# Moving the copy of a block's row indices to the head of VectorE's iteration in a sorted mixture of experts

## The chip, the cores and the metric

One core of a Trainium2 chip runs the whole program in one launch. The metric is the device time of one execution in microseconds; the kernel before took 960.97 us (median of 3 runs, 960.18 to 963.61).

## The reference

The input `x` has 8 x 256 tokens of 128 numbers. Four sublayers are added to it in turn, each on a layer-normalised input: a cross attention to a context, a block of its own with latent attention and a mixture of experts (`L0_ffn`), a second cross attention, and a mixture of experts with capacity (`L1_ffn`). The change lies in the experts of `L0_ffn`, which are

```python
probs = softmax(t @ router_w)
vals, idx = top_k(probs, 2)
w = vals / sum(vals)
hid = silu(t @ w1[e]) * (t @ w3[e])
y = sum over the 2 chosen e of w_e * (hid @ w2[e])
```

with 8 experts, 2048 tokens, 128 features and 256 hidden units an expert.

## The kernel before

The five engines run queues of their own, in order, and meet through semaphores. The two choices of 2048 tokens are 4096 rows. They are sorted by expert into blocks of 128 rows (`P`), each block with rows of one expert only; the last block of an expert is filled up, so there are `BLOCKS` = 40 of them. `find_rows` (L1192 to L1220) leaves two tables on chip, `from_row` and `to_row`, with a column for each block: the row of `token_rows` that each of its 128 places reads, and the row of `block_out` that it writes. A place without a row reads row 0 and writes beyond the end, which is left out.

A block goes through these stages:

- VectorE, `find` (L1095 to L1101): copies the block's columns of the two tables to `in_from` and `out_to`, one element a partition. Ahead of that it waits until the gather (L1098) and the scatter (L1099) of the block eight before, which used the same two buffers, have landed.
- GpSimd, `fetch` (L600 to L607): an indirect DMA gathers the 128 rows with their weights into `block_in`.
- TensorE, `tokens` (L1674 to L1679): waits for the gather and transposes the block. ScalarE copies the result to SBUF (L822).
- TensorE, `up` (L1681 to L1688): one product with `w1` and `w3` of the block's expert side by side. The expert's number is a register that `load_expert` (L1665, L1666) reads from `block_ei`. ScalarE applies silu to one half (L828).
- VectorE, `hidden` (L1103 to L1108): multiplies the halves, the gated product (L1107). TensorE transposes it in `turn` (L1690 to L1697, the transposes at L1696), ScalarE copies that (L834).
- TensorE, `down` (L1699 to L1707): the product with `w2`, again with a number that was read for it.
- VectorE, `weigh` (L1110 to L1113): multiplies by the row's weight (L1112).
- GpSimd, `send` (L609 to L614): an indirect DMA scatters the result to `block_out`.

The stages are pipelined by hand. `run_blocks` (L199 to L212) is called once for each engine with pairs of a lag and a stage: in iteration b a stage with lag k works on block b - k, and the stages of one iteration run in the order of the pairs. So in iteration b GpSimd issues the gather of block b, then the scatter of block b - 6; TensorE reads the expert numbers, transposes block b - 2, transposes the product of block b - 5, and multiplies for blocks b - 6 and b - 3. The first `RING` = 8 iterations are written out, then a loop (L205) makes a turn for each eight blocks, four turns in all, and what is left over follows. There are 8 buffers each for the indices, the gathered rows and the results, and two for what lies between. When all scatters have landed, SP loads `block_out` back and VectorE adds it (L1125), and the second cross attention begins.

Of the kernel before, what the change touches and what calls it, by code (L numbers as in the profile page):

```python
# [198 lines left out]
def run_blocks(eng, *stages):  # L199

    for b in range(RING):
        for lag, what in stages:
            if b >= lag:
                what(Block(0, b - lag))
    with eng.Fori(0, BLOCKS // RING - 1) as r:  # L205
        for j in range(RING):
            for lag, what in stages:
                what(Block(r + 1, j - lag))
    for b in range(BLOCKS, BLOCKS + max(lag for lag, _ in stages)):
        for lag, what in stages:  # L210
            if b - lag < BLOCKS:
                what(Block(0, b - lag))  # L212


def program(nc, x, ctx_in, w_square, biases, g1, g2, w_down, w_qk, w_v, w_up, router, w1, w2, w3,
            gate_w, c_fc, c_proj, consts, rope_tables, head_masks, token_rows, block_out, out):

    with ExitStack() as stack:  # L218
# [833 lines left out]
        def experts_dve(dve, n):  # L1052
# [37 lines left out]
            dve.wait_ge(s["lg_sb"], 4)  # L1090
            gates(dve, n)
            (queues_dve if n else blocks_dve)(dve)

        def blocks_dve(dve):
            def find(b):  # L1095


                b.wait(dve, block_loaded[b.ring], 16 * b.turn)  # L1098
                b.wait(dve, block_sent[b.ring], 16 * b.turn)  # L1099
                for to, table in ((in_from, from_row), (out_to, to_row)):  # L1100
                    dve.tensor_copy(to[b.ring][:], table[:, bass.ds(b.idx, 1)]).then_inc(F["info"], 1)  # L1101

            def hidden(b):  # L1103
                dve.wait_ge(F["silu"], b.idx + 1)

                b.wait(dve, F["h_turned"], b.idx - 1)
                dve.tensor_tensor(block_h[b.par], block_s[b.par], ST[b.par][:, 0, 2 * P:4 * P], ALU.mult)\  # L1107
                    .then_inc(F["hid"], 1)  # L1108

            def weigh(b):  # L1110
                dve.wait_ge(F["down"], b.idx + 1)
                dve.tensor_scalar(block_y[b.ring], (OT, W[2])[b.par][:, 0:P], block_in[b.ring][:, D:ROW], None, ALU.mult)\  # L1112
                    .then_inc(F["y"], 1)  # L1113

            run_blocks(dve, (4, hidden), (6, weigh), (0, find))

            dve.wait_ge(merged, 4)
            for r in range(4):
                tiles = slice(4 * r, 4 * r + 4)
                back, before_it = back_in[r]  # L1120
                dve.wait_ge(back, before_it + 16 * CHOICES)
                for k in range(CHOICES):
                    if k:
                        dve.wait_ge(F["sum"], CHOICES * r + k)
                    dve.tensor_tensor(X[:, tiles, :], X[:, tiles, :], added[k][:, tiles, :], ALU.add).then_inc(F["sum"], 1)  # L1125
            dve.wait_ge(F["sum"], 4 * CHOICES)
# [723 lines left out]
```

## Time and profile before

| | us |
|---|---|
| median of 3 runs | 960.97 |
| lowest and highest run | 960.18, 963.61 |
| span of the profiled execution (the page gives no other time for it) | 961.0 |
| TensorE busy in it | 692.8 (72%) |
| VectorE busy | 536.2 (56%) |
| ScalarE busy | 381.5 (40%) |
| GpSimd busy | 333.8 (35%) |
| first gather to last scatter of the sorted blocks | 429.3 to 549.8 |

PE is TensorE, PEld its weight loads, DVE VectorE, ACT ScalarE, POOL GpSimd; a q behind the name means the engine's sequencer, which also does the register work. An instruction's idle time is that of its engine just ahead of it, with what ended it; "issue" means that the engine waited for nothing that the profile shows. PEclk is the granted clock of TensorE as a share of full speed. The landing of a DMA is counted from its issue.

### The profile page before, as it was taken

The page shows a single profiled execution, that of the slowest core. Times are in us where ns is not written, and L with a number is a line of the kernel's source. Part 1 is how long each engine was busy: PE and PEld are TensorE (multiplying, and loading weights), DVE is VectorE, ACT ScalarE, POOL GpSimd, SP SyncE. Part 2 cuts the span into 40 slices and gives each one's busy share as a digit, 9 for nine tenths or more (in the row PEclk, how much of TensorE's full clock was granted, in tenths as well). Part 3 has the DMA queues.
Part 4 walks back from the last instruction along what each step waited for, and adds up shares of the span by engine and source line. Part 5 has one row for each costly group of instructions (what it writes and reads, how often), then busy time and mean ns, then how long its engine had stood idle before and what let it go on. Part 6 is the DMA issues. An engine that isn't in the chain of part 4 may idle for free. (4 is left out here: it accounts for less than half of the span.)

```text
span 961.0 us, 18196 instructions
## 1 busy us (share of the span) xinstructions
PE 692.8 (72%) x6284; PEld 491.0 (51%) x6285; DVE 536.2 (56%) x1378; ACT 381.5 (40%) x664; POOL 333.8 (35%) x406
## 2 busy tenths in 40 slices
PE   2699999838999996417777516989898851498760
PEld 2577787626777774403444314656565440365540
DVE  4777777437777863672333236788887468021110
ACT  2265665513555654204333202566665520232210
POOL 2322111033222200335677513222221012678765
PEclk9999999955999999558999955899999955699875
DMA  6700000000000000051111130000000015222332
GB/s 200 240 7 8 6 0 2 2 1 1 2 2 0 1 2 1 23 68 38 44 48 45 25 101 6 7 13 6 0 1 1 2 44 89 44 36 33 42 26 19
DMA packets 36434, 29.70 MB, mean 31 GB/s; under 512 B 5431, under 2 KB 31370, under 8 KB 36372
## 3 DMA queue, kind: packets, MB, share of 16 engines
q1 hardware_dynamic: 26772, 19.37, 8.3%
q0 software_dynamic: 9600, 9.50, 6.2%
q8 instruction: 40, 0.66, 0.3%
q14 instruction: 22, 0.18, 0.1%
HBM read 19.37 MB, written 10.52 MB: 31 GB/s over the span
## 5 line engine op out<-in xcount | busy, mean ns | idle before, releaser
L971 DVE TENSOR_REDUCE row_max<-W 128x4 f32<-128x512 f32 (+1 forms) x320 | 205.4, 684 | 74.3 <-PE W L1464 54.9
L749 ACT ACTIVATE PT<-ST 128x768 f32<-128x768 f32 (+1 forms) x192 | 161.9, 879 | 84.1 <-PE ST L1496 56.3
L1461 PE MATMUL W<-KS,QS 96*128 96x256 bf16 (+1 forms) x768 | 135.5, 271 | 22.9 <-DVE KS L963 7.1
L1461 PEld LDWEIGHTS W<-KS,QS 96*128 96x128 bf16 x768 | 73.3, 102 | 63.0 <-issue 15.7
L1492 PE MATMUL ST<-QS,KS 128*128 128x256 bf16 x384 | 103.1, 280 | 2.5 <-DVE QS L990 2.1
L1515 PE MATMUL OT<-PT,VA 128*32 128x256 f32 (+1 forms) x1536 | 89.4, 350 | 1.0 <-ACT PT L749 1.0
L1464 PE MATMUL W<-const_b 128*128 128x128 bf16 x512 | 85.4, 228 | 0.0
L523 POOL TENSOR_TENSOR qk_s<-qk_s,qk_t 128x256 f32<-128x256 f32 (+1 forms) x16 | 15.9, 995 | 183.6 <-DVE qk_t L936 183.6
L646 POOL DMA_INDIRECT out<-w_sb,to_row x40 | 62.6, 1565 | 20.3 <-issue 10.4
L1443 PE MATMUL W<-const_b,parts 128*96 128x128 bf16 x640 | 57.8, 238 | 12.9 <-POOL parts L543 9.0
L507 POOL TENSOR_TENSOR rstd<-var_eps,half_neg 128x2 f32<-128x2 f32 x24 | 16.9, 705 | 138.5 <-DVE var_eps L898 138.5
L739 ACT ACTIVATE KS<-W,hmask 96x1024 bf16<-96x1024 bf16 (+1 forms) x64 | 53.0, 891 | 19.7 <-PE W L1443 19.5
L1443 PEld LDWEIGHTS W<-const_b,parts 128*96 128x96 bf16 x640 | 46.9, 135 | 25.4 <-DVE row_max L971 11.6
L1515 PEld LDWEIGHTS OT<-PT,VA 128*32 128x32 f32 x1536 | 40.2, 109 | 32.8 <-issue 7.5
L1496 PE MATMUL ST<-const_b 128*128 128x128 bf16 x256 | 56.6, 221 | 0.0
L1495 PE MATMUL ST<-QS,KS 128*128 128x128 bf16 x256 | 56.5, 221 | 0.0
L1494 PE MATMUL ST<-const_b 128*128 128x128 bf16 x256 | 56.5, 221 | 0.0
L1464 PEld LDWEIGHTS W<-const_b 128*128 128x128 bf16 x512 | 52.5, 103 | 0.3
L605 POOL DMA_INDIRECT PT<-token_rows,in_from x40 | 39.0, 974 | 32.5 <-DVE out_to L1101 23.4
L1139 DVE COPY yT<-OT 128x320 f32<-128x320 f32 x8 | 3.9, 492 | 78.2 <-issue 53.9
L533 POOL TENSOR_TENSOR rest<-qk_s,parts 128x256 f32<-128x256 f32 (+1 forms) x48 | 28.7, 619 | 52.0 <-ACT parts L719 52.0
L612 POOL DMA_INDIRECT block_out<-PT,out_to x40 | 40.5, 1012 | 15.6 <-issue 11.3
(248 smaller groups left out, 1428.0 us busy)
## 6 DMA issues: line engine op xcount, KB each, us to landing
token_rows<-rows SPq DMA_DIRECT2D x4, 1032.0 KB, 11.6
ctx<-in_ctx SPq DMA_DIRECT2D x16, 128.0 KB, 2.2
w_sb<-in_L_ffn_w SPq DMA_DIRECT2D x2, 1024.0 KB, 7.3
cf_sb<-in_L_ffn_c_fc SPq DMA_DIRECT2D x1, 2048.0 KB, 15.3
w_sb<-block_out SPq DMA_DIRECT2D x8, 256.0 KB, 4.6
out<-X SPq DMA_DIRECT2D x1, 1024.0 KB, 5.1
const_f<-const_c SPq DMA_DIRECT2D x1, 672.5 KB, 7.8
PT<-token_rows,in_from POOLq DMA_INDIRECT x40, 2.6
```

Of the source, the lines that this page charges most:

```text
L646: pool.indirect_dma_start(out.rearrange("b s d -> (b s) d"), bass.IndirectOffsetOnAxis(ap=to_row[:, n:n + 1], axis=0), y_tok[e % 2][:, q, ...
L739: last = act.activation(dst[:, 0:L.quad, j, :], bank, ACT.Copy, scale=hmask[0:MROW, col + j:col + j + 1])
L749: act.activation(PT[p % 4][:, :, 0:L.cols], ST[p % 2][:, :, 0:L.cols], ACT.Exp, scale=L.scale).then_inc(s["exp"], 1)
L971: dve.tensor_reduce(row_max[:, i, h:h + k], bank[:, 0:k * t].rearrange("p (h t) -> p h t", t=t), AX.X, ALU.max).then_inc(s["w_dve"], 1)
L1443: last = pe.transpose(bank[0:MROW, g * S + i * P:g * S + (i + 1) * P], parts[m.par][:, "QK".index(name), c:c + MROW], ident_b)
L1461: last = pe.matmul(bank[:, j * t:(j + 1) * t], QS[m.par][0:MROW, h // L.per_group, i * P:(i + 1) * P], KS[m.par][0:MROW, h, 0:t], start=Tr ...
L1464: last = pe.matmul(bank[:, j * t + i * P:j * t + (i + 1) * P], ident_b, masks[:, mask_of(L, i), :], start=False, stop=True)
L1492: last = pe.matmul(bank[:, 0:S], KS[b.par][:, h, 0:P], rhs, start=True, stop=not L.causal)
L1494: pe.matmul(bank[:, 0:P], ident_b, masks[:, 3 + mask_of(L, 0), :], start=False, stop=True)
L1495: pe.matmul(bank[:, S:S + P], KS[b.par][:, h, P:S], rhs[:, P:S], start=True, stop=False)
L1496: last = pe.matmul(bank[:, S:S + P], ident_b, masks[:, 3 + mask_of(L, 1), :], start=False, stop=True)
L1515: last = pe.matmul(OT[32 * g:32 * g + 32, (q // 2) * S + lo:(q // 2 + 1) * S], VA[b.par][:, j, h, :], PT[(h // 2) % 4][:, h % 2, src:src + ...
```

## The change

In VectorE's call of `run_blocks`, `find` is the first stage of an iteration and no longer the last. It keeps its lag of 0: it works on the same block in the same iteration, ahead of the gated product of block b - 4 and the weighting of block b - 6. Its two waits (L1098, L1099) move with it. Nothing else differs.

```diff
-            run_blocks(dve, (4, hidden), (6, weigh), (0, find))
+            run_blocks(dve, (0, find), (4, hidden), (6, weigh))
```

## Rows read from the trace of the kernel before

**Rows 1.** One stretch: us; busy PE, PEld, DVE, ACT, POOL; PEclk; DMA; GB/s.
```profile
472.40:494.20 21.80, 16.80 (x72) 9.07 (x72) 7.23 (x32) 8.25 (x24) 15.92 (x16) 1.00 0.18 47
```

**Rows 2.** What L1679 and L605 waited for, whole span: us, times.
```profile
  DMA PT<-token_rows,in_from: 30.9, 33
...
  DVE out_to L1101: 23.4, 12
```

**Rows 3.** Timeline, two blocks: start us, us, engine, line, operation, [idle before <-releaser].
```profile
502.35 0.30 PE L1679 MATMUL W<-const_f,PT 128*128 128x128 f32 x1 [0.57 <-DMA PT<-token_rows,in_from]
...
503.43 1.02 POOL L612 DMA_INDIRECT block_out<-PT,out_to  x1 [0.30 <-issue]
503.54 0.35 DVE L1112 TENSOR_SCALAR PT<-OT,PT 128x128 f32<-128x128 f32 x1 [0.90 <-PE OT L1705]
503.87 0.14 DVE L1101 COPY out_to<-to_row 128x1 int32 x1
...
504.83 0.97 POOL L605 DMA_INDIRECT PT<-token_rows,in_from  x1 [0.38 <-issue]
...
504.86 0.30 PE L1679 MATMUL W<-const_f,PT 128*128 128x128 f32 x1 [0.40 <-DMA PT<-token_rows,in_from]
504.91 0.42 DVE L1107 TENSOR_TENSOR TT<-TT,ST 128x256 f32<-128x256 f32 x1 [0.90 <-ACT TT L828]
...
506.06 0.35 DVE L1112 TENSOR_SCALAR PT<-W,PT 128x128 f32<-128x128 f32 x1 [0.72 <-PE W L1705]
...
507.43 0.97 POOL L605 DMA_INDIRECT PT<-token_rows,in_from  x1 [0.31 <-issue]
...
507.50 0.30 PE L1679 MATMUL W<-const_f,PT 128*128 128x128 f32 x1 [0.53 <-DMA PT<-token_rows,in_from]
...
507.65 0.41 PE L1696 MATMUL ST<-const_f,TT 128*128 128x128 f32 x2
```

**Rows 4.** Landing: all gathers; gathers from 518 to 530; all scatters.
```profile
DMA to landing us min/median/max: 2.5/2.6/4.0
...
DMA to landing us min/median/max: 2.6/3.5/3.6
...
DMA to landing us min/median/max: 2.1/2.3/2.5
```

**Rows 5.** TensorE's sequencer (ns min/median/max, starts), and its transpositions at a loop's turn.
```profile
L1666 PEldq TENSOR_LOAD <-block_ei x80: 296/302/493, 432.3 to 545.8; - x80
...
L205 PEldq COMPARE_BRANCH  x4: 76/210/217, 467.0 to 535.0; - x4
...
L1666 PEldq SEQ_ASSERT  x1: 18/18/18, 507.2 to 507.2; - x1
...
L1666 PEldq SEQ_ASSERT  x1: 18/18/18, 513.1 to 513.1; - x1
...
L1666 PEldq SEQ_ASSERT  x1: 18/18/18, 516.1 to 516.1; - x1
...
510.21 0.30 PE L1679 MATMUL W<-const_f,PT 128*128 128x128 f32 x1 [0.62 <-DMA PT<-token_rows,in_from]
...
513.36 0.30 PE L1679 MATMUL W<-const_f,PT 128*128 128x128 f32 x1 [1.04 <-DMA PT<-token_rows,in_from]
...
516.27 0.30 PE L1679 MATMUL W<-const_f,PT 128*128 128x128 f32 x1 [0.55 <-issue]
```

**Rows 6.** Timeline of the start and the end of the blocks.
```profile
437.90 0.94 POOL L605 DMA_INDIRECT PT<-token_rows,in_from  x1 [3.60 <-DVE out_to L1101]
...
440.62 0.30 PE L1679 MATMUL W<-const_f,PT 128*128 128x128 f32 x1 [1.13 <-DMA PT<-token_rows,in_from]
442.93 0.30 PE L1679 MATMUL W<-const_f,PT 128*128 128x128 f32 x1 [0.30 <-issue]
445.85 0.30 PE L1679 MATMUL W<-const_f,PT 128*128 128x128 f32 x1 [0.90 <-DMA PT<-token_rows,in_from]
...
540.11 0.30 PE L1679 MATMUL W<-const_f,PT 128*128 128x128 f32 x1 [0.64 <-DMA PT<-token_rows,in_from]
```

## The prediction

> **What bounds the kernel now.** The stretches by engine come first: in the sorted expert blocks no engine is full. In the undisturbed stretch TensorE is busy 16.80 us of 21.80 and GpSimd 15.92 [rows 1]. So something waits in a ring, and the waits say which: TensorE's transposition of a block's tokens (L1679) waits 30.9 us in 33 waits for the gather, and GpSimd's gather (L605) 23.4 us in 12 waits for VectorE's copies of the row indices (L1101) [rows 2]. The timeline of two blocks shows the ring [rows 3]: transposition at 502.35, weighting (L1112) at 503.54 (1.19 later), out_to copied by 504.01 (another 0.47), the gather starts at 504.83 (0.82 after the copy), and the transposition two blocks on starts at 507.50 (2.67 after the gather, whose median landing is 2.6 [rows 4]). That is 5.15 us for two blocks, 2.58 a block.
>
> Two queues stand close by. GpSimd issues one gather and one scatter a block, 0.97 + 1.02 us with 0.30 ahead of each [rows 3]: 2.59. TensorE's own sequencer reads two expert numbers a block out of SBUF, 0.30 us each [rows 5]; in one undisturbed block the assert on the second stands at 507.2. Where no wait is named, the transposition starts 0.17 after that assert (516.1, 516.27), so here it could start at 507.37, where it started at 507.50: 2.51 us from the one at 504.86. At the end of each eight blocks it is slower: 510.21 to 513.36 is 3.15, of which at most 0.1 was a wait for the gather, since the assert stands at 513.1; 513.36 to 516.27 is 2.91, where the row names no wait but issue [rows 5]. I take 3.12 and 2.93, to allow for that 0.1 and for some spread of the other four turns.
>
> So why are the blocks not at 2.6? From block 6's transposition at 445.85 to block 39's at 540.11 there are 33 intervals in 94.26 us [rows 6], 2.86 each. A late gather goes into the ring whole: landings reach 4.0, and in the stretch near the end their median is 3.5 [rows 4], which makes the ring 5.15 + 0.9 = 6.05, 3.03 a block. So does the slow turn of the loop.
>
> **The change part by part.** The same 40 pairs of copies are issued, and nothing else on any queue: gather and scatter keep their order on GpSimd, SP is not touched. What moves is the place of the pair on VectorE, past the product (L1107) and the weighting (L1112) of its iteration.
>
> *What is removed.* The gather no longer follows the weighting of its own iteration. The ring is then: transposition, weighting (1.19 + 0.35), 0.82 to GpSimd (taken from copy to gather, the same pair of engines), the scatter 1.02, 0.30, the next gather, 2.67 to a transposition three blocks on: 6.35, or 2.12 a block. With landings of 3.5 it is 2.42, with 4.0 2.58. The late gathers then fit in.
>
> *What is added.* L1098 and L1099 now stand at the head of the iteration. The gather of eight blocks ago is long in. The scatter is not: the one issued at 503.43 lands 2.3 later [rows 4], at 505.73, and the copies that need it would now be due as soon as the weighting ends, 503.89. VectorE waits there about 1.8 us, with L1107 and L1112 queued behind it. How long after a landing the pair is done, no row shows: at least the 0.14 of a copy, at most 0.82, the hand-over from VectorE to GpSimd [rows 3]; I take 0.4, nearer to the copies, since a transposition starts 0.07 after its gather's landing (2.67 against 2.6). So: until 506.1. The product, at 504.91 today, starts 1.2 late and ends at 506.5; the transpose L1696 that needs it is at 507.65 [rows 3], so 1.1 is left. The weighting, at 506.06 today, ends at 506.9; GpSimd can have it 0.82 later, 507.7, and its scatter follows the gather of 507.43 at 508.70: 1.0 is left. GpSimd gets the indices at 506.1 + 0.82 = 506.95 for a gather at 507.43. So the new wait is covered while GpSimd keeps its pace. If that cover goes, the wait closes a ring of its own: landing 2.3, 0.4, 0.82, gather 0.97, 0.30 to the scatter two blocks on, 4.79 for two blocks, 2.40 a block. It stays under 2.59 up to a landing of 2.7, and the longest row is 2.5 [rows 4]; with 0.82 in place of 0.4 it is 2.61.
>
> *What is late next.* With rings of 2.12 and 2.40, the queues are left: TensorE's 24 normal intervals at 2.51, four into a new turn of the loop at 3.12, five behind them at 2.93, in sum 60.2 + 12.5 + 14.7 = 87.4; GpSimd's 33 at 2.59 are 85.5. TensorE's sum is the longer, so 94.26 becomes 87.4: **6.9 us**. If the queues cannot even each other out, every normal interval takes GpSimd's 2.59: 89.3, 5.0 us. If the loop's turns hide, GpSimd's 85.5: 8.8 us. I take TensorE's, since a block has about 1 us to spare against 0.3 to 0.6 that it has to make up.
>
> *The turn of the loop.* Its compare and branch lasts 0.21 on TensorE's queue (median) [rows 5], a part of the 0.6 by which 3.12 exceeds 2.51. The Trainium skill (Advanced Engine Details and Errata, Control Flow Timing) gives about 108 ns for a compare-and-branch; by it four turns would be 0.4 us shorter. The row decides, and the sum holds its intervals as measured.
>
> *The fill.* Index pair 4 now goes ahead of the first product. Gather 4, at 437.90 today, had GpSimd idle for 3.60 ahead of it [rows 6], so it can be at about 434.6. Block 4's transposition at 440.62 had waited 1.13 on that gather; the next block's shows an idle of 0.30 with no wait [rows 6]. So TensorE starts 0.83 sooner, and block 5, which waited for nothing, passes that on: **0.8 us**; bounds 0 (if it is lost behind ScalarE) and 1.4 (with part of block 6's 0.90).
>
> *The end.* After block 39's transposition there are no gathers; the rest of the stage is as before, and all behind it starts as much sooner.
>
> Sum: 6.9 + 0.8 = 7.7 off the span of 961.0, which is 0.03 above the median of the runs: **953.3**. Bounds from the parts: 5.0 + 0 gives 956.0, 8.8 + 1.4 gives 950.8.
>
> **The rivals.** *GpSimd alone is the bound* (the turns of the loop hide): 8.8 + 0.8, 951.4. For it: no row shows how much of a turn GpSimd would see, against it stands the 2.91 with no wait named [rows 5].
>
> *Nothing is gained*: the scatter's landing, waited for at the head, gives a ring as long as today's mean. (L + 2.49) / 2 = 2.86 needs L = 3.2. Or the change does not do what it says, because GpSimd was bound by its own queue and the copies only look like the releaser: about 961. Against both: the longest scatter landing is 2.5, and the 23.4 us of waits stand on the copies.
>
> *Slower*: the scatter lands as late as the late gathers, 3.5, once it follows a gather more closely. The ring is (3.5 + 2.49) / 2 = 3.0, and 33 times 0.14 more is 4.6; at 4.0, the longest landing in rows 4, it is 3.25 and 12.9. The middle, 8.7, less the fill's 0.8, gives 968.9. It decides from L = 3.2. The Trainium skill (DMA: Bandwidth & Descriptors, Anatomy of one DMA) speaks for this: the wait for the write's receipt is most of a DMA's fixed time, surprisingly long when HBM is written, and the scatter writes HBM. The trace does not agree here: 2.3 for the scatter, 2.6 for the gather [rows 4].
>
> **How the numbers follow.** TensorE's queue 0.66, GpSimd's 0.14, nothing gained 0.13, slower 0.07. The forecast's own range is 951 to 956. The range goes from 950.5 (the lower bound less a little) to 958.0: it holds the first two cases and takes some of the third, for the unknown 0.4 behind the landing, which counts 33 times. A measurement here tells about 0.5%, 4.8 us, from no change: faster is below 956.2, which leaves 0.02 of the forecast to "same". Faster 0.78, same 0.15, slower 0.07.
>
> **What would show it.** Gathers waiting for the copies only in the fill (3 or 4 waits), and the copies themselves waiting 1 to 2 us for the scatter. TensorE's L1679 waiting less for gathers, more on issue; blocks at 2.6 near the end too, where they now take 3.0. Wrong if VectorE's wait passes on to L1696 or to the scatter, if scatters land above 2.7, or if blocks stay above 2.75.

## The result and the profile after

The changed kernel takes 953.91 us (median of 4 runs, 951.98 to 955.42) against 961.61 for the kernel before (4 runs, 960.18 to 963.61): a ratio of 0.9917 [0.9892, 0.9942], 7.7 us less. The profiled execution has a span of 953.6 (run time 955.38), against 961.0.

First the sorted blocks themselves, cut at rows that both timelines have:

| us | before | after | less |
|---|---|---|---|
| first gather to block 6's transposition (the fill) | 16.54 | 14.80 | 1.74 |
| 33 intervals, block 6 to block 39 | 94.26 | 87.69 | 6.57 |
| block 39's transposition to the last scatter's issue | 8.75 | 8.76 | 0 |
| first gather to last scatter | 119.55 | 111.25 | 8.30 |

The rest of the 7.4 between the two spans lies outside the blocks: the first gather starts 1.61 later (430.92 for 429.31), and behind the last scatter there is 0.71 less. In the profiles of kernels that change nothing there, the first gather stands anywhere from 427.7 to 430.9, and the stretch behind the last scatter takes 408.1 to 412.1, so a difference of a few us between two profiles is read from the block stage alone.

Busy time of the engines in eight gathers' time, in the columns of [rows 1]:

```profile
469.09:489.89 20.80, 16.28 (x71) 8.64 (x70) 7.84 (x32) 8.25 (x24) 15.92 (x16) 1.00 0.19 49
```

GpSimd's 15.92 us for eight pairs of DMAs is the same as before, to the hundredth; only the idle time about it has shrunk, 5.88 to 4.88. The granted clock is at its higher level in both (1.00).

Instructions and waits of the lines L605 (gather), L1679 (transposition), L612 (scatter) and L1101 (copies), whole span, us and times:

```profile
  DVE out_to L1101: 10.2, 3
  issue: 8.5, 28
  DVE PT L1112: 3.5, 9
...
DMA to landing us min/median/max: 2.4/2.6/3.7
...
  issue: 68.7, 66
  DMA PT<-token_rows,in_from: 11.3, 10
...
DMA to landing us min/median/max: 2.1/2.3/3.9
...
  DMA block_out<-PT,out_to: 35.9, 32
```

The gather waits for the copies 3 times, where it did 12 times [rows 2], and these three are in the fill (a fourth, named otherwise by the trace, is shown below). The transposition waits for the gather 10 times, 11.3 us, where it was 33 times, 30.9 us; it waits on issue now. The copies have a wait of their own: 32 times, 35.9 us, for the scatter.

The timeline of two blocks in the steady part:

```profile
494.00 0.15 DVE L1101 COPY in_from<-from_row 128x1 int32 x1 [0.78 <-DMA block_out<-PT,out_to]
494.10 0.15 DVE L1101 COPY out_to<-to_row 128x1 int32 x1
494.11 1.02 POOL L612 DMA_INDIRECT block_out<-PT,out_to  x1 [0.30 <-issue]
494.28 0.42 DVE L1107 TENSOR_TENSOR TT<-TT,ST 128x256 f32<-128x256 f32 x1
494.36 0.30 PE L1679 MATMUL W<-const_f,PT 128*128 128x128 f32 x1 [0.62 <-issue]
...
494.51 0.41 PE L1696 MATMUL ST<-const_f,TT 128*128 128x128 f32 x2
...
495.43 0.97 POOL L605 DMA_INDIRECT PT<-token_rows,in_from  x1 [0.30 <-issue]
...
495.56 0.35 DVE L1112 TENSOR_SCALAR PT<-OT,PT 128x128 f32<-128x128 f32 x1 [0.86 <-PE OT L1705]
...
496.63 0.15 DVE L1101 COPY in_from<-from_row 128x1 int32 x1 [0.71 <-DMA block_out<-PT,out_to]
496.73 0.15 DVE L1101 COPY out_to<-to_row 128x1 int32 x1
...
496.75 0.30 PE L1679 MATMUL W<-const_f,PT 128*128 128x128 f32 x1 [0.37 <-issue]
...
496.80 1.01 POOL L612 DMA_INDIRECT block_out<-PT,out_to  x1 [0.40 <-issue]
```

The scatter of 494.11 lands 2.3 later, at about 496.41, and the copies that waited for it are done at 496.88, 0.47 behind the landing. The weighting that used to stand ahead of them ends at 495.91, so the two are apart now. GpSimd shows next to nothing but the 0.30 that it leaves ahead of any DMA. In the timeline of GpSimd alone this goes on for long stretches:

```profile
463.89 0.97 POOL L605 DMA_INDIRECT PT<-token_rows,in_from  x1 [0.30 <-issue]
...
487.29 0.97 POOL L605 DMA_INDIRECT PT<-token_rows,in_from  x1 [0.31 <-DVE PT L1112]
488.57 1.02 POOL L612 DMA_INDIRECT block_out<-PT,out_to  x1 [0.30 <-issue]
489.89 0.97 POOL L605 DMA_INDIRECT PT<-token_rows,in_from  x1 [0.30 <-issue]
491.51 1.02 POOL L612 DMA_INDIRECT block_out<-PT,out_to  x1 [0.65 <-DVE out_to L1101]
492.83 0.98 POOL L605 DMA_INDIRECT PT<-token_rows,in_from  x1 [0.30 <-issue]
```

From 463.89 to 489.89 there are ten intervals of 2.60: its queue is full. A releaser named ahead of a gap of 0.30 is nothing, as the gap is there without one too. Then comes a gap of 0.65. Its row names the copies, but by the kernel the scatter waits for the weighting of its block, and that ended at 490.62, 0.89 ahead of the scatter; the copies ended only 0.22 ahead of it. Four scatters behind the last gather, which wait for nothing else, start 0.85 to 0.89 behind their weighting (533.36 to 539.58). So this is a turn of TensorE's loop, whose transpositions stand at 485.65, 488.75 and 491.67 (3.10 and 2.92): through a later weighting it reaches GpSimd as 0.35 more.

The place where the slower rival would have shown itself occurs once:

```profile
456.60 1.02 POOL L612 DMA_INDIRECT block_out<-PT,out_to  x1 [0.31 <-issue]
...
460.22 0.15 DVE L1101 COPY in_from<-from_row 128x1 int32 x1 [2.39 <-DMA block_out<-PT,out_to]
460.33 0.15 DVE L1101 COPY out_to<-to_row 128x1 int32 x1
...
460.77 0.34 DVE L1112 TENSOR_SCALAR PT<-W,PT 128x128 f32<-128x128 f32 x1
...
461.29 0.97 POOL L605 DMA_INDIRECT PT<-token_rows,in_from  x1 [1.07 <-DVE PT L1112]
```

This scatter took 3.4 to land. The copies waited 2.39 and were done at 460.48, and the gather that reads them started 0.81 later, the hand-over from VectorE to GpSimd that the prediction took (0.82): 0.77 lost (1.07 less 0.30). The row names the weighting (L1112), but that ended only 0.18 ahead of the gather, and by the kernel the gather waits for the copies and for the weighting of the block eight before, which is long done. So the loss is the prediction's ring of the added wait: scatter, landing, copies, gather.

### The profile page after: what moved, and what is told of

Its sections match the earlier page's. It is cut to its first block and busy times, and to the rows that moved or that the text cites. A ratio compares the mean times of both kernels' runs of the same rounds, so it can differ in the third digit from the quotient of the medians.

```text
span 953.6 us, 18196 instructions
## 1 busy us (share of the span) xinstructions
PE 692.1 (73%) x6284; PEld 491.6 (52%) x6285; DVE 539.4 (57%) x1378; ACT 381.5 (40%) x664; POOL 333.9 (35%) x406
## 5 line engine op out<-in xcount | busy, mean ns | idle before, releaser
L605 POOL DMA_INDIRECT PT<-token_rows,in_from x40 | 39.0, 976 | 22.2 <-DVE out_to L1101 10.2
L612 POOL DMA_INDIRECT block_out<-PT,out_to x40 | 40.5, 1012 | 17.5 <-issue 10.9
```

## The experiments

Each edit is made to the changed kernel unless it says otherwise. Ratios are to the kernel before on the same chip. All stage times are differences of rows of the timelines, cut as in the table above.

| run | fill | 33 intervals | first gather to last scatter | median us | ratio |
|---|---|---|---|---|---|
| before | 16.54 | 94.26 | 119.55 | 961.61 | |
| after | 14.80 | 87.69 | 111.25 | 953.91 | 0.9917 [0.9892, 0.9942] |
| after_again | 14.74 | 87.43 | 110.93 | 952.59 | 0.9936 [0.9917, 0.9956] |
| split_copies | 14.64 | 87.33 | 110.72 | 953.27 | 0.9934 [0.9917, 0.9951] |
| wait_one_scatter_more | 14.90 | 161.14 | 185.87 | 1027.58, one run | |
| copies_between | 16.23 | 88.10 | 113.09 | 955.41 | 0.9957 [0.9941, 0.9974] |
| fill_old | 16.27 | 88.81 | 113.84 | 956.26 | 0.9955 [0.9939, 0.9972] |
| spread_before | 16.31 | 89.99 | 115.07 | 957.62 | 0.9972 [0.9958, 0.9986] |
| spread_after | 14.92 | 87.68 | 111.35 | 952.73 | 0.9925 [0.9902, 0.9949] |
| one_number_before | 16.35 | 92.36 | 116.81 | 958.56 | 0.9989 [0.9974, 1.0005] |
| one_number_after | 13.74 | 88.46 | 110.30 | 952.91 | 0.9932 [0.9915, 0.9948] |
| half_scatters | 14.85 | 86.85 | 109.17 | 955.46 | 0.9958 [0.9942, 0.9973] |
| half_scatters_one_number | 13.25 | 81.27 | 101.18 | 946.60 | 0.9864 [0.9842, 0.9887] |
| kept_numbers_split | 13.34 | 87.63 | 109.13 | 948.90 | 0.9888 [0.9871, 0.9905] |

The runs with half of the scatters have no scatter of block 39, so theirs ends a block earlier; and they fill `block_out` beforehand, which lies outside the blocks, so of them only the first two columns are read.

### Again, and with the new wait moved away

The changed kernel once more, unedited:

> The changed kernel itself, timed beside the three others of this call. Theory: the ring through the copies is gone, and the blocks go at the pace of TensorE's sequencer and GpSimd's two DMAs; ratio to the kernel before about 0.992, with 87 to 88 us from block 6's transposition to block 39's (94.26 before). Rival, that the 6.6 us in this stretch were one run's luck: a ratio of 0.997 or more.

It repeats: 0.9936, 87.43 for the 33 intervals.

In the second run only the copy that needs the gather's landing stays at the head; the copy of `to_row`, which needs the scatter's, goes to the end of the iteration, with a semaphore of its own for GpSimd's scatter (the last line of the edit):

```diff
...
-            run_blocks(dve, (0, find), (4, hidden), (6, weigh))
+            run_blocks(dve, (0, find), (4, hidden), (6, weigh), (0, find_to))
```

> Only the copy to in_from stands at the head of the iteration; the copy to out_to goes back to its end, with the wait for the scatter, and GpSimd's scatter waits for it by a semaphore of its own. So VectorE no longer waits for a scatter ahead of the product and the weighting. Theory (that wait is covered by the pace of the two queues): 0 to 1.5 us faster than the changed kernel, 87 us from block 6 to block 39. Rival (the wait costs about its 1.1 us a block, 35.9 us in all): at least 5 us faster than the changed kernel.

It takes the same time, 110.72 us for the blocks against 110.93. Its waits from 448 to 530 us (us, times, longest) show where VectorE's went (L1111 is the product here, L1101 the copy at the head):

```profile
DVE TT L1111 <- ACT TT L830: 26.5, 31, 1.0
...
DVE in_from L1101 <- issue: 0.6, 3, 0.2
```

VectorE now waits for ScalarE's silu, 26.5 us, instead of the scatter, 34.3 us in 31 waits in the same stretch of the changed kernel, and nothing comes sooner for it. So the wait that the change added is covered; that it holds the kernel back at 87 us is refuted.

That it can do so is shown by the third run, in which the copies also wait for the scatter of the next buffer, the one issued a block later:

```diff
                 b.wait(dve, block_sent[b.ring], 16 * b.turn)
+                b.wait(dve, block_sent[(b.ring + 1) % RING], 16 * (b.turn + (b.ring == RING - 1)))
```

> The changed kernel, where the copies at the head wait for one scatter more, that of the block seven before. Theory (the new wait closes a ring of its own, landing 2.3, copies 0.4, hand-over 0.82, gather 0.97, 0.30, which was two blocks long and is now one): 4.8 to 5.0 us a block, 33 blocks take 158 to 165 us in place of 87.7, so the kernel is about 70 us slower than the changed one. Rival (the wait stands off every ring): no change.

Its 33 intervals take 161.14, 4.88 a block, and GpSimd's gathers wait where they had not:

```profile
DVE in_from L1102 <- DMA block_out<-PT,out_to: 123.0, 31, 4.4
POOL PT L605 <- DVE PT L1113: 80.7, 31, 3.0
```

Here too the second row names the weighting, but a gather starts 0.82 behind the end of the copies (483.75 after 482.93) and, by the kernel, waits for these. The prediction's ring of the wait, 4.79 us, holds two blocks in the changed kernel and one block here. One scatter more to wait for turns a wait that costs nothing into one of 74 us (1027.58 against 953.91).

### How far ahead the copies have to go

Behind the product, ahead of the weighting only:

```diff
-            run_blocks(dve, (0, find), (4, hidden), (6, weigh))
+            run_blocks(dve, (4, hidden), (0, find), (6, weigh))
```

> The copies stand behind the gated product and ahead of the weighting. Theory (what counts is that the gather no longer follows the weighting of its own iteration): the same as the changed kernel in the steady part, and index pair 4 is again behind the first product, so the 0.8 to 1.7 us of the fill are lost: ratio to the kernel before 0.993 to 0.995. Rival (the copies must be ahead of the product): half of the gain lost or more, 0.996 or above.

The 33 intervals come to 88.10, 0.4 to 0.7 above the changed kernel's two profiles, and the fill to 16.23, nearly that of before. The ratio, 0.9957 [0.9941, 0.9974], lies just above the 0.993 to 0.995 expected and does not exclude the rival's 0.996; the stage times tell the two apart, as 6.2 of the 6.6 to 6.8 us of the intervals are kept. So leaving the weighting behind gives the steady gain, and passing the product gives the fill's.

The other way round, the old order in the first eight iterations and the new one after them:

```diff
-    def run_blocks(eng, *stages):
+    def run_blocks(eng, *stages, fill=None):
...
-        for lag, what in stages:
+        for lag, what in fill or stages:
...
-            run_blocks(dve, (0, find), (4, hidden), (6, weigh))
+            run_blocks(dve, (0, find), (4, hidden), (6, weigh), fill=((4, hidden), (6, weigh), (0, find)))
```

> The changed kernel, but with the old order of the stages in the first eight iterations. Theory: the gain of the fill (0.8 us forecast, 1.7 in the profile) is lost and the rest kept: 1 to 2 us slower than the changed kernel, ratio to the kernel before 0.993 to 0.995, and 87 to 88 us from block 6 to block 39. Rival (the fill carries more of the gain): ratio 0.996 or more.

The fill loses its 1.5 us, as it should. But the 33 intervals are 88.81, 1.1 to 1.4 longer, though of their blocks only 6 and 7 had their copies in the old order: 2.6 to 2.9 us in all, more than the 1 to 2 expected. What the fill gains is also a lead that the first intervals draw on; that is argued from the sums and was not tried by itself.

### The late gathers

Where do the landings of 3.5 come from [rows 4]? Places without a row all read row 0. Here, in the kernel before, each of them reads another row, the one with the number of its partition:

```diff
+            if n == 0:
+                then(dve.tensor_scalar(no_row[:], row_1[:], 0.0, lane_no, ALU.is_equal, ALU.mult))
+                then(dve.tensor_tensor(row_no[:], row_no[:], no_row[:], ALU.add))
```

> The kernel before, where a place without a row reads the row of its own partition number (1 to 128) in place of row 0, for two more short operations on VectorE ahead of the blocks (about 0.4 us). Theory (the late gathers are those of blocks with many places that read one row, and before the change each one goes into the ring whole): landings at 2.6 near the end too, and 3 to 4.5 us faster than the kernel before. Rival (the lateness has another cause): landings of 3.5 stay, and the time is the same.

The landing of the gathers from 512 to 531 us, in the same view as [rows 4]:

```profile
L605 POOL DMA_INDIRECT PT<-token_rows,in_from x8: 967/974/976, 511.2 to 530.4; - x8
...
DMA to landing us min/median/max: 2.4/2.5/2.5
```

2.5 where it was 3.5, and the blocks take 4.5 us less in the profiles. The kernel as a whole gains 2.7 (0.9972 [0.9958, 0.9986]), a little under the 3 to 4.5 expected. So the late gathers near the end come from many places reading one row, and the old ring paid some 4 us for them. One late gather stays, block 11's with 3.6; the last section comes back to it.

The same edit on the changed kernel:

> The changed kernel with the same edit of the places without a row. Theory (after the change a landing of 3.5 fits into the ring): within 0.7 us of the changed kernel, so that the two edits do not add up. Rival (late gathers still cost): 3 to 4 us faster than the changed kernel.

111.35 against 111.25 for the blocks: nothing. The late gathers of the changed kernel (up to 3.7) already fit in its longer ring. So up to half of what the reordering wins is time that the late gathers cost in the old order: 4.5 of 8.3 us in the blocks of the profiles, 2.7 of some 7 by the ratios.

### Which queue is late next

TensorE's sequencer reads the expert's number out of SBUF twice a block. One read less, with `down` using the number read for `up` (that of the block three later):

```diff
-                load_expert("down", b)
+                expert["down"] = expert["up"]
```

> The kernel before with one read of an expert number a block in place of two, the second product using the number of another block's expert. Theory (before the change the ring through the copies is the bound, and TensorE's queue only at the turns of the loop): at most 2.5 us faster than the kernel before, from five turns with about 0.5 each. Rival (TensorE's queue was the bound before): 0.3 to 0.5 us a block, 10 us or more.

> The changed kernel with one read of an expert number a block in place of two: the second product uses the number that the first product of the same iteration read, so it multiplies with the weights of another block's expert. Theory (TensorE's sequencer sets 2.51 in a normal block and 3.1 and 2.9 at a turn of the loop): its intervals fall by about 0.5, GpSimd's 2.60 are left, 33 times that is 85.8 where 87.7 were measured, so about 2 us faster than the changed kernel, and the transposition waits for gathers again. Rival (GpSimd alone is the bound already): within 0.5 us of it.

In the kernel before it gives 1.9 us in the intervals and 0.65 behind them, 0.9989 [0.9974, 1.0005] for the kernel: as expected, its gather ring stood ahead of that queue. In the changed kernel about 2 us were expected and did not come. From the first gather to block 39's transposition it takes 102.20 (13.74 + 88.46) where the changed kernel's profiles have 102.49 and 102.17; 0.66 is won behind that, where GpSimd has no gathers any more. The waits from 448 to 530 us say why:

```profile
PE W L1679 <- DMA PT<-token_rows,in_from: 17.2, 27, 1.6
...
POOL block_out L612 <- issue: 9.1, 30, 0.3
POOL PT L605 <- issue: 8.5, 28, 0.3
```

TensorE waits for gathers again, and GpSimd issues them as fast as it can. From gather 8 to gather 39 it takes 81.89, against 82.20 with both reads. So GpSimd's queue alone holds the pace.

The other queue alone: GpSimd leaves out every second scatter, TensorE keeps both reads:

```diff
...
+                if b.ring % 2:
+                    pool.sem_inc(block_sent[b.ring], 16)
+                    return
```

> The changed kernel without the scatters of every second block (their buffers count as free at once; block_out is filled from x at the start of the program, so that every row holds a number). GpSimd then issues 3.86 us for two blocks, 1.93 a block. Theory (two queues side by side, TensorE's sequencer needs 87.4 from block 6 to block 39 by itself): that stretch stays between 86.5 and 87.9 us, and the blocks as a whole are at most 1 us shorter. Rival (GpSimd alone is the bound after the change): the stretch falls by several us, to 80 or less.

The 33 intervals take 86.85, only 0.6 to 0.8 less. The waits from 448 to 530 us; L1689 is the transposition here, L612 the gather:

```profile
POOL PT L612 <- DVE out_to L1111: 20.4, 16, 1.3
PE W L1689 <- issue: 15.8, 30, 1.1
```

GpSimd has time to wait, and TensorE starts 30 of its transpositions on issue. That GpSimd alone sets the pace is refuted. Each of the two queues is enough to hold it by itself: 86.85 with TensorE's, 88.46 with GpSimd's, the latter behind a fill that is 1.1 shorter.

Both relieved at once:

> The changed kernel with both queues relieved: without the scatters of every second block, and with one read of an expert number a block (the second product then multiplies with another block's expert). Theory (each of the two queues alone was enough to hold the pace, which is why one read less gained under 1 us): now 24 intervals of 2.1 and 9 of 2.5, 72 to 78 us from block 6 to block 39, 10 us or more faster than either edit alone. Rival (something else, such as the wait for the scatter, holds the pace): 85 us or more.

81.27: the two together are worth 6 us where each alone was worth under 1, but 72 to 78 was expected. The waits from 450 to 520 us name what came instead:

```profile
DVE in_from L1111 <- DMA block_out<-PT,out_to: 23.9, 14, 1.9
POOL PT L612 <- DVE out_to L1111: 12.8, 10, 1.4
...
POOL PT L612 <- DVE in_from L1111: 6.4, 5, 1.3
```

GpSimd waits for copies, and these for the scatter: the ring of the added wait, 2.40 a block by the prediction, 2.46 here (81.27 / 33). The expectation had left it out. That this ring is the limit is read from the waits and not tried by itself.

### A version that does better

Each block's number is read once and kept in a register for the three blocks until `down` needs it, so that the whole computation is done; with the split copies:

```diff
...
+                no = pe.value_load(block_ei[0:1, bass.ds(b.idx, 1)], min_val=0, max_val=NE - 1)
+                expert["up"] = no
+                pe.reg_mov(kept_no[b.ring % 4], no)
...
-                load_expert("down", b)
+                expert["down"] = pe.snap(kept_no[b.ring % 4], min_val=0, max_val=NE - 1)
```

> The split copies, and each expert number read once and kept in one of four registers until the second product needs it three iterations later, so that all is computed as before. Theory: 0.5 to 1.5 us faster than the changed kernel, ratio to the kernel before 0.990 to 0.993, with the gain at the turns of the loop. Rival: the register moves cost what the read did, and it is the same as the changed kernel.

948.90 us, 0.9888 [0.9871, 0.9905]: faster than the kernel before, and more so than the 0.990 to 0.993 expected; by the ratios it is faster than the changed kernel too (0.9936 in after_again). The gain was expected at the turns of the loop and is not there. In the block stage 1.8 us of the gain over after_again is seen: 1.4 in the fill and 0.6 behind block 39, while the 33 intervals stay at 87.63, as GpSimd's queue is full: from 448 to 528 us its gathers start on issue 30 times, with 0.3 at most ahead of each. That is less than half of the 4.6 between its ratio and that of after_again; the rest lies outside the blocks or between the two sets of runs, and was not traced.

## Why the prediction came out

953.3 was predicted, 953.91 measured, inside the range and inside the forecast's own range of 951 to 956. The steps were not all right.

**The ring removed: as forecast.** The gather no longer follows the weighting of its iteration. Gathers wait for copies 3 times in the fill, and once more behind the late scatter. Near the end, with landings of 3.5, the transpositions stand at 523.03, 525.60, 528.28, 530.92 and 533.41: 2.49 to 2.68, where blocks of 3.0 were read out of [rows 4]. spread_after shows directly that the late gathers cost nothing any more.

**The added wait: covered, as forecast; its size was off.** The copies follow the landing by 0.47 (0.4 taken), and split_copies shows the cover. But the wait is 1.1 us on average (35.9 / 32), not 1.8. The prediction started it at the end of the weighting as the old timeline had it, 0.11 behind a scatter's start [rows 3]. In the new one the weighting starts 1.45 behind the scatter (494.11, 495.56), as GpSimd no longer lags.

**What is late next: the sum near, the one queue named too narrowly.** 87.4 was forecast for the 33 intervals, 87.69 and 87.43 came. But the step took TensorE's 87.4 to exceed GpSimd's 85.5 by 1.9, and the runs do not show such a gap. The sum is near in part by luck, as its terms missed both ways. The 24 normal intervals took 61.35 (2.56 each) where 60.2 was put, mostly because the third interval at each turn of the loop is some 2.7 and not 2.51. The two at the end of the last turn, put at 3.12 and 2.93, took 2.64 and 2.49, 0.9 less. In the changed kernel GpSimd is full for ten blocks on end. What its 85.5 lacked are stalls that its queue does not make up: from gather 8 to gather 39 it needs 31 x 2.60 = 80.6 and takes 82.20, and the 1.6 are 0.77 behind the late scatter, 0.35 and 0.3 at two turns of the loop, and 0.1 at each of two other scatters. One queue or the other alone gives the same pace within about a microsecond. The rival with GpSimd alone (951.4) failed by those stalls, and half_scatters speaks against it by itself: TensorE's queue alone holds 86.85.

**The fill: mis-sized.** 0.8 was forecast with an upper bound of 1.4, and 1.74 came. Block 4 came 0.86 sooner, as forecast. The step that failed is "block 5, which waited for nothing, passes that on". Timeline of the fill:

```profile
436.21 0.95 POOL L605 DMA_INDIRECT PT<-token_rows,in_from  x1 [0.30 <-issue]
...
439.30 0.42 PE L1679 MATMUL W<-const_f,PT 128*128 128x128 f32 x1
...
441.37 0.27 PE L1679 MATMUL W<-const_f,PT 128*128 128x128 f32 x1
...
443.00 0.27 PE L1679 MATMUL W<-const_f,PT 128*128 128x128 f32 x1
...
445.72 0.30 PE L1679 MATMUL W<-const_f,PT 128*128 128x128 f32 x1 [0.74 <-issue]
```

Gather 4 no longer waits 3.60 but the bare 0.30. Blocks 4 and 5 are 1.63 apart (441.37, 443.00), where they were 2.31 apart [rows 6], and the idle 0.30 on issue ahead of block 5 is gone. A gap on issue was read as a fixed time, and it was not one. TensorE's granted clock does not explain the shorter fill: in both profiles it rises from 0.50 to 1.00 (1.2 to 2.4 GHz) inside it, with TensorE busy without a gap just before, and counted from the first gather about 1 us later in the changed kernel (between 441 and 442, where it was between 438 and 439).

**The end: as forecast**, 8.76 for 8.75.

So the total is near because the fill's 0.9 too little stands beside 0.3 too much for the intervals, and because the rest of the profiled execution took back 0.9 (1.61 less 0.71). That these cancel is chance. The forecast also set the span of 961.0 beside run times, and a run's time is some 1.8 above its span (955.38 and 953.6 for the changed kernel). That moves the base, not the 7.7.

**The slower rival** did not come: scatters land at a median of 2.3, as before. Its mechanism is real, though. One scatter at 3.4 cost 0.77, and wait_one_scatter_more shows what it costs when it decides every block. The Trainium skill (DMA: Bandwidth & Descriptors, Anatomy of one DMA) puts most of a DMA's fixed time into the receipt of the write, heaviest with HBM as the target. By the rows the scatter into HBM lands sooner than the gather into SBUF, 2.3 against 2.6 in both kernels; they do not show the receipt apart from the rest.

## What to carry over

When a step that feeds a queue is moved ahead of work that it does not depend on, write down the ring that each of its waits closes, with its length and how many blocks it holds: 4.79 us for two blocks cost nothing, the same for one block cost 74 us. The gain ends at the next queue, and if two queues lie within a few per cent of each other, relieving one gives nothing: take both sums with the stalls that a full queue cannot make up, not with the median instruction alone. A gap that the trace puts down to issue can close when the work ahead of it comes sooner; bound it by zero, not by its present length. And the releaser that a row names is checked against the kernel's own waits: here rows named the copies where the weighting counted, and the weighting where the copies did.

## What was not expected of the hardware

Gathers in which many places read the same row land 3.5 us after their issue, and 2.5 with a row for each place, at the same number of places (spread_before). Single transfers come late without that: block 11's gather with 3.6 in spread_before and 4.0 in the kernel before, and block 5's scatter with 3.4 in the changed kernel, where all others up to block 39's gather land within 2.6, and with 3.4 again in after_again. In each of these four profiles a packet of the instruction queue moves while that transfer is under way: at 457.8 (the gather issued at 456.27), 458.2 (456.57), 457.7 (the scatter issued at 456.60) and 455.6 (454.27). Block 3's gather in the fill, with 3.3 to 3.7 in the four, has such a packet in its time too. No run moved the packet, so that it is the cause is argued from these coincidences and not shown.
